# Gathers ahead of both scatter-adds: the order of GpSimd's transfers in the loops over the experts' tiles

## The chip, the core and the metric

The kernel runs on one core of one Trainium2 chip. The metric is the device time of one execution in microseconds (us). PE is TensorE, DVE is VectorE, ACT is ScalarE, POOL is GpSimd and SP is SyncE; a line number such as L700 is a line of the kernel before.

## What is computed

A block of a network on 4 × 1024 tokens of width 256: a gated recurrence with its projections, and then a mixture of 8 experts of which each token uses two. Both are modulated by rows that are computed from a small condition `c`; one of them, `gb`, gates the experts' result. The part that matters here, cut from the reference:

```python
gate_scores = softmax(x @ Wg + bg)
topk_scores, topk_idx = top_k(gate_scores, 2)
combine_w = einsum(topk_scores / sum(topk_scores), one_hot(topk_idx, 8))
for e in range(8):
    h = gelu(x @ W1[e] + b1[e])
    y = h @ W2[e] + b2[e]
    output = output + y * combine_w[..., e:e + 1]
x = x + gb * output
```

## The kernel before, in words

The recurrence's part comes first. While it runs, each token's row is sent to two places of a table in HBM, `disp_x`, one per chosen expert, so that an expert finds its tokens as consecutive rows. The experts then work on tiles of 256 rows (a full tile, `parts == 2`) or of 128 rows (a half tile, `parts == 1`). Eight full tiles with a fixed program come first (the early tiles here, L717 on); the rest is run in loops whose counts are known only at run time (L745 on, one expert after the other), and a last full tile stands behind the loops.

The five engines each run their own program, written out by hand in order, and meet at semaphores. `counter` (L332 on) keeps the wanted value of each semaphore: `due(name, by)` adds `by` to the wanted value and then waits for it, `grow` adds without a wait. In the loops the values lie in registers, and on GpSimd each `due` also bumps a tick semaphore (L349).

One full tile goes as follows. SP loads the rows (`xin`). PE turns them (`turn`, L1145), ACT and DVE split them into a high and a low part (`high_rows`, `low_rows`), and DVE's `columns` (L1396) copies the rows' metadata, the token's number and the number of its gate row among them, to `xm`; ahead of that it waits for `gb_loaded`, that is for the gates `gbr` of the tile that is about to be finished, as their gather reads `xm`. PE multiplies with W1 (`layer1`, L1154, eight pieces f of 128 columns), ACT takes the gelu, DVE makes the low part `hl` (L1631), and PE multiplies with W2 (`layer2`, L1181), which needs that `hl`. `layer2` of piece 0 of a tile follows `layer1` of pieces 0 to 5. At the end of a tile DVE's `result` adds the bias (`ytmp`, L1652) and, for each half j of 128 rows, waits for the semaphore `y_sent0` or `y_sent1` (the scatter-add of the same half of the tile before has landed), writes the tokens' numbers (`tokb`, L1658) and the weighted rows (`ysb`, L1660), and bumps `y_ready`. Only then does DVE begin with `hl` of the next tile.

GpSimd's part of a tile is in `tile` (L746 on). `add(j)` (L700) scatters the 128 rows of `ysb` to the output in HBM by an accumulating indirect transfer, and `gather` (L695) fetches the gate rows of the next tile to `gbr` by two indirect transfers, once `xm` holds its metadata (`meta_copied`). The second add waits until the first has landed, and the first of the next tile until both of the tile before have:

```python
def add_first():
    due("y_ready", 1)
    due("y_sent0")
    due("y_sent1")
    add(0)

def add_second():
    due("y_sent0", 16)
    add(1)
    grow("y_sent1", 16)
```

The order in a full tile is first add, gathers, second add; in a half tile first add, gathers. In the first tile of experts 1 to 6 GpSimd also makes three pieces of the next expert's low weights (`split_low`, L291), ahead of everything else of that tile.

Of the kernel before, what the change touches and what calls it, by code (L numbers as in the profile page):

```python
# [55 lines left out]
def build(nc, x, rms, split, W_K, W_ugg, W_out, Wg, bg, W1, b1, W2, b2, c, wmod, out):  # L56
# [9 lines left out]
    with ExitStack() as ctx:  # L66
# [220 lines left out]
        def split_low(e, n, q):  # L287

            r = slice(q * 512, (q + 1) * 512)
            e.wait_ge(S["split_high1" if q < 4 else "split_high2"], 4 * n + q % 4 + 1)  # L290
            e.tensor_tensor(SL[n % 2][:, split_at(q)], wraw[n % 2][:, r], SH[n % 2][:, split_at(q)].bitcast(F32), ALU.subtract)\  # L291
                .then_inc(S["split_low1" if q < 4 else "split_low2"], 1)
# [28 lines left out]
        def more_tiles(e, rs, n, tile):  # L321
            k, half = count_of(e, rs, n)
            with e.If_ne(half, 0):
                tile(False, 1)
            with e.Fori(0, k):
                tile(False, 2)
# [5 lines left out]
        def counter(e, engine, names):  # L332

            now = dict.fromkeys(names, 0)
            then, ahead, rl = {}, {}, {}

            def grow(name, by):
                if rl:
                    e.reg_add(rl[name], rl[name], by)
                else:  # L340
                    now[name] += by

            def due(name, by=0):
                if by:
                    grow(name, by)
                if rl:
                    e.wait_ge(S[name], rl[name])
                    if engine in ("pool", "sp"):
                        e.sem_inc(S["tick_" + engine], 1)  # L349
                elif now[name]:  # L350
                    e.wait_ge(S[name], now[name])

            def to_registers():
                for name in names:
                    r = e.alloc_register(f"{engine}_{name}")
                    e.reg_mov(r, now[name])
                    rl[name] = r

            def tile_begins(i):

                if i == NE - 2:
                    then.update(now)
                if i == NE - 1:
                    for name in names:
                        n = 2 * now[name] - then[name]
                        r = e.alloc_register(f"{engine}_{name}")
                        e.reg_mov(r, n)
                        ahead[name] = (r, n)

            def loops_begin():  # L370
                for name in names:
                    r, n = ahead[name]
                    assert n == now[name]
                    rl[name] = r

            return due, grow, to_registers, tile_begins, loops_begin
# [171 lines left out]
        def pool_program(e):  # L548
# [141 lines left out]
            due, grow, to_registers, _, _ = counter(e, "pool", ("y_ready", "meta_copied", "y_sent0", "y_sent1", "gb_loaded"))  # L690

            def gather():
                due("meta_copied", 1)
                for j in range(2):
                    e.indirect_dma_start(out=gbr[:, j, :], out_offset=None, in_=modd.rearrange("b (n d) -> (b n) d", d=D),  # L695
                                         in_offset=bass.IndirectOffsetOnAxis(ap=xm[:, j, 5:6].bitcast(I32), axis=0))\
                        .then_inc(S["gb_loaded"], 16)

            def add(j):
                e.indirect_dma_start(out=out_rows, out_offset=bass.IndirectOffsetOnAxis(ap=tokb[:, j:j + 1], axis=0),  # L700
                                     in_=ysb[:, j, :], in_offset=None, compute_op=ALU.add)\
                    .then_inc(S["y_sent1" if j else "y_sent0"], 16)

            def add_first():
                due("y_ready", 1)
                due("y_sent0")
                due("y_sent1")
                add(0)
# [5 lines that stand above are left out]
# [3 lines left out]
            for i in range(NE):  # L717
                if i == 0:
                    e.wait_ge(S["x2_stored0"], 16 * (NG // 2))
                    e.wait_ge(S["x2_stored1"], 16 * (NG // 2))  # L720
                if i in (2, 3):
                    send(g - 1, i - 2)
                if i in (4, 5):
                    send(g, i - 4)
                add_first()
                if i == 0:
                    ln2_modulate_half(0)
                    ln2_modulate_half(1)
                due("y_ready", 1)
                gather()  # L730
                add_second()
# [13 lines left out]
            for n in range(E):  # L745
                def tile(first, parts):  # L746
                    if first and n + 1 < E:
                        e.wait_ge(S["split_low1"], 4 * (n + 2))
                        e.wait_ge(S["split_low2"], 4 * (n + 1) + 1)
                        for q in range(5, 8):  # L750
                            split_low(e, n + 1, q)
                    add_first()
                    if parts == 2:
                        due("y_ready", 1)
                    gather()
                    if parts == 2:
                        add_second()
                    else:
                        grow("y_sent0", 16)

                if 0 < n < E - 1:
                    tile(True, 2)
                more_tiles(e, ks, n, tile)
# [1053 lines left out]
```

## Time and profile before

| | us |
|---|---|
| median of 3 runs (lowest, highest) | 702.21 (699.34, 702.36) |
| the profiled execution's own time | 701.31 |
| its span, from first to last instruction | 699.2 |
| PE busy | 670.9 (96%) |
| DVE busy | 503.0 (72%) |
| ACT busy | 415.8 (59%) |
| POOL busy | 396.0 (57%) |

The profiled execution lies 0.9 us under the median, and 2.1 us of it lie outside of the span. Busy times of PE are modelled ends of pipelined matmuls, so that short waits can vanish in them. A transfer that GpSimd issues shows as busy only while its descriptors are made; its landing is told by the semaphore, and the chain of waits gives it as a piece of its own, named DMA, that begins with the issue.

### The profile page before, as it was taken

The numbers are of one execution on the slowest core, as the hardware profiler recorded it, in microseconds if no ns is written. First come the engines' busy times: TensorE is split into PE (matmuls) and PEld (weight loads), VectorE is DVE, ScalarE is ACT, GpSimd is POOL, SyncE is SP. The second block draws the span as 40 slices with busy tenths as digits, with TensorE's granted clock in tenths as the row PEclk, the third lists the DMA queues.
The fourth block names the chain that finished last, engine by engine and source line by source line (L and its number), as shares of the span: only waits on it lengthen the run. The fifth ranks groups of instructions, "written<-read, shape, count | busy, mean of one in ns | idle before, by whom it ended". The sixth has DMA issues, their size and how long they took to land.

```text
span 699.2 us, 16034 instructions
## 1 busy us (share of the span) xinstructions
PE 670.9 (96%) x4794; PEld 616.3 (88%) x4794; DVE 503.0 (72%) x1752; ACT 415.8 (59%) x1067; POOL 396.0 (57%) x316
## 2 busy tenths in 40 slices
PE   5799999899999999989999999999999999999994
PEld 2578888788888888989999999999999999999994
DVE  4878798999988889677765466567875576485553
ACT  4556656555564655677565576566766566474652
POOL 2065555778668476466774446446666256373534
PEclk9799999999999999999999999999999999999998
DMA  8290210313010521437554454576644645644332
GB/s 304 81 298 1 60 62 20 109 40 124 32 61 32 182 72 46 122 60 202 102 123 85 70 133 74 128 168 157 186 79 75 163 97 100 167 71 77 64 60 40
DMA packets 50219, 72.14 MB, mean 103 GB/s; under 512 B 5998, under 2 KB 42076, under 8 KB 50144
## 3 DMA queue, kind: packets, MB, share of 16 engines
q0 software_dynamic: 16384, 26.93, 21.1%
q1 hardware_dynamic: 33760, 44.32, 20.6%
q8 instruction: 34, 0.56, 0.3%
q14 instruction: 41, 0.34, 0.2%
HBM read 48.32 MB, written 23.01 MB: 102 GB/s over the span
## 4 chain that ended last, share of the span: by engine, by line
PE 76%; DVE 9%; DMA 5%; issue 4%; ACT 2%; POOL 2%; SPq 0%; DVEq 0%; POOLq 0%; ACTq 0%
PE yb L1181 24%; PE mm L1045 18%; PE mm L1154 17%; PE yb L1070 6%; PE yb L1154 2%; PE tp L1154 2%; DMA out_x<-ysb,tokb 2%; PE tp L1145 2%; DMA gbr<-mod_rows,xm 1%; PE tp L1060 1%; DVE ob L1408 1%; DMA h2all<-in_L_wmod 1%; DVE ytmp L1652 1%; DMA mb<-mod_rows 1%; ACT xnb L811 1%
## 5 line engine op out<-in xcount | busy, mean ns | idle before, releaser
L700 POOL DMA_INDIRECT out_x<-ysb,tokb x66 | 105.9, 1605 | 149.0 <-DVE ysb L1660 109.3
L967 ACT ACTIVATE hh<-mm,vT 128x256 fp32r<-128x256 f32 (+1 forms) x222 | 105.7, 476 | 118.3 <-PE mm L1154 109.9
L1181 PE MATMUL yb<-SH,hh 128*128 128x256 f32 x528 | 151.8, 288 | 1.8 <-DVE hl L1631 1.7
L1181 PE MATMUL yb<-SL,hh 128*128 128x256 f32 x528 | 147.1, 279 | 0.0
L1181 PE MATMUL yb<-SH,hl 128*128 128x256 f32 x528 | 147.1, 279 | 0.0
L1631 DVE TENSOR_TENSOR hl<-mm,hh 128x256 fp32r<-128x256 f32 (+1 forms) x222 | 88.7, 405 | 51.3 <-ACT mm L968 49.0
L1154 PE MATMUL mm<-fh,SH 128*128 128x256 f32 x396 | 111.3, 281 | 0.0
L1154 PE MATMUL mm<-fl,SH 128*128 128x256 f32 x396 | 110.2, 278 | 0.0
L1154 PE MATMUL mm<-fh,SL 128*128 128x256 f32 x396 | 110.1, 278 | 0.0
L1045 PE MATMUL mm<-xh,WH 128*128 128x512 f32 x256 | 107.5, 420 | 1.6 <-DVE xl L1387 1.4
L1181 PEld LDWEIGHTS yb<-SH,hh 128*128 128x128 f32 x528 | 99.4, 188 | 3.5 <-DVE hl L1631 3.2
L1045 PE MATMUL mm<-xl,WH 128*128 128x512 f32 x256 | 101.0, 395 | 0.0
L1045 PE MATMUL mm<-xh,WL 128*128 128x512 f32 x256 | 100.9, 394 | 0.0
L1181 PEld LDWEIGHTS yb<-SL,hh 128*128 128x128 f32 x528 | 100.1, 190 | 0.0
L968 ACT ACTIVATE mm<-mm,vT 128x256 f32<-128x256 f32 (+1 forms) x222 | 99.7, 449 | 0.0
L1181 PEld LDWEIGHTS yb<-SH,hl 128*128 128x128 f32 x528 | 99.2, 188 | 0.0
L695 POOL DMA_INDIRECT gbr<-mod_rows,xm x72 | 72.1, 1002 | 22.1 <-issue 21.6
L1154 PEld LDWEIGHTS mm<-fh,SH 128*128 128x128 f32 x396 | 74.4, 188 | 0.9 <-DVE fl L1392 0.8
L658 POOL DMA_INDIRECT disp_x<-h2all,pos x64 | 63.4, 990 | 20.6 <-issue 17.1
L1154 PEld LDWEIGHTS mm<-fl,SH 128*128 128x128 f32 x396 | 75.0, 189 | 0.0
L1154 PEld LDWEIGHTS mm<-fh,SL 128*128 128x128 f32 x396 | 74.3, 188 | 0.0
L1045 PEld LDWEIGHTS mm<-xh,WH 128*128 128x128 f32 x256 | 48.8, 191 | 13.7 <-issue 2.4
(276 smaller groups left out, 1483.2 us busy)
## 6 DMA issues: line engine op xcount, KB each, us to landing
xin<-disp_x SPq DMA_DIRECT2D x72, 132.0 KB
wraw<-in_L_ffn_W SPq DMA_DIRECT2D x8, 1024.0 KB
h2all<-in_L_ffn_W SPq DMA_DIRECT2D x8, 1024.0 KB, 5.8
xb<-in_L_attn_x SPq DMA_DIRECT2D x8, 512.0 KB, 4.5
out_x<-x2b SPq DMA_DIRECT2D x8, 512.0 KB, 4.2
mb<-mod_rows SPq DMA_DIRECT2D x3, 768.0 KB, 6.5
wraw<-in_L_attn_W_ugg SPq DMA_DIRECT2D x1, 1536.0 KB, 11.5
gbr<-mod_rows,xm POOLq DMA_INDIRECT x72, 3.8
```

Source lines behind the costliest of these rows:

```text
L658: e.indirect_dma_start(out=Xd, out_offset=bass.IndirectOffsetOnAxis(ap=p[:, j:j + 1], axis=0), in_=h2all[:, j, :], in_offset=None).then_in ...
L695: e.indirect_dma_start(out=gbr[:, j, :], out_offset=None, in_=modd.rearrange("b (n d) -> (b n) d", d=D), in_offset=bass.IndirectOffsetOnAx ...
L700: e.indirect_dma_start(out=out_rows, out_offset=bass.IndirectOffsetOnAxis(ap=tokb[:, j:j + 1], axis=0), in_=ysb[:, j, :], in_offset=None, ...
L811: i = e.activation(xnb[:, j, :], hb[g % 4][:, j, :], ACT.Copy, scale=rin[:, g % 2, j:j + 1])
L967: e.activation(hh[:, f, c_], u, ACT.Gelu_apprx_tanh, bias=bias)
L968: e.activation(u, u, ACT.Gelu_apprx_tanh, bias=bias)\
L1045: i = e.matmul(mm[q][:, :], a[:, k, c0:c0 + 128], b[g % 2][:, k, :], start=(k == 0 and t == 0), stop=(k == 1 and t == 2))
L1070: i = e.matmul(yb[j // 2][:, (j % 2) * D:(j % 2 + 1) * D], og[:, n % 2, j * 128:(j + 1) * 128], wog[(g // 2) % 2][:, hc, :], start=(hc == ...
L1145: i = e.transpose(rowsT[:, k, j * 128:(j + 1) * 128], xin[:, j, k * 128:(k + 1) * 128], ident[:, :])
L1154: i = e.matmul(bank(f, banks)[:, 0:TE], a[:, k, f * 128:(f + 1) * 128], b[:, k, :], start=(k == 0 and t == 0), stop=(k == 1 and t == 2))
L1181: i = e.matmul(yb[0][:, j * D:(j + 1) * D], a[:, f, j * 128:(j + 1) * 128], b[:, f, :], start=(f == 0 and j == 0 and t == 0), stop=(f == N ...
L1631: e.tensor_tensor(hl[:, f, w_], bank(f, banks)[:, w_], hh[:, f, w_].bitcast(F32), ALU.subtract)\
```

## The change

In the loops' `tile`, GpSimd waits at once for all of the tile's `y_ready` (two in a full tile, one in a half tile), issues the two gathers for the next tile, and then both adds, where it had issued the first add, the gathers and the second add. The early tiles and what stands behind the loops keep their order. No other engine's program is touched.

```diff
-            def add_first():
-                due("y_ready", 1)
+            def add_first(ready=1):
+                if ready:
+                    due("y_ready", 1)
                 due("y_sent0")
                 due("y_sent1")
                 add(0)
...
-                    add_first()
-                    if parts == 2:
-                        due("y_ready", 1)
+                    due("y_ready", parts)
                     gather()
+                    add_first(0)
                     if parts == 2:
                         add_second()
                     else:
```

GpSimd in the loop over an expert's full tiles, before (L339 counts in a register, L695 are the gathers, L700 the adds):

```order
L700 DMA out_x<-ysb,tokb 4096x256 [waits s_y_ready,s_y_sent0,s_y_sent1]
L339 REGISTER_ALU
L339 REGISTER_ALU [waits s_y_ready]
L695 DMA gbr<-mod_rows,xm 128x256 [waits s_meta_copied]
L695 DMA gbr<-mod_rows,xm 128x256
L339 REGISTER_ALU
L700 DMA out_x<-ysb,tokb 4096x256 [waits s_y_sent0]
```

The same loop in the changed kernel:

```order
L339 REGISTER_ALU
L339 REGISTER_ALU [waits s_y_ready]
L695 DMA gbr<-mod_rows,xm 128x256 [waits s_meta_copied]
L695 DMA gbr<-mod_rows,xm 128x256
L700 DMA out_x<-ysb,tokb 4096x256 [waits s_y_sent0,s_y_sent1]
L339 REGISTER_ALU
L700 DMA out_x<-ysb,tokb 4096x256 [waits s_y_sent0]
```

The two gathers have moved from between the adds to ahead of the first, and the wait of the second add for the first now has nothing between the two.

GpSimd at the start of an expert's first tile, where the three pieces of the next expert's low weights (L291) come first, before:

```order
L291 TENSOR_TENSOR SL<-wraw,SH 128x512 [waits s_split_high2,s_split_low2,s_split_low1]
L291 TENSOR_TENSOR SL<-wraw,SH 128x512 [waits s_split_high2] x2
L339 REGISTER_ALU
L700 DMA out_x<-ysb,tokb 4096x256 [waits s_y_ready,s_y_sent0,s_y_sent1]
L339 REGISTER_ALU
```

The same place in the changed kernel:

```order
L291 TENSOR_TENSOR SL<-wraw,SH 128x512 [waits s_split_high2,s_split_low2,s_split_low1]
L291 TENSOR_TENSOR SL<-wraw,SH 128x512 [waits s_split_high2] x2
L339 REGISTER_ALU
L339 REGISTER_ALU [waits s_y_ready]
L695 DMA gbr<-mod_rows,xm 128x256 [waits s_meta_copied]
```

The three pieces still stand ahead of all transfers of their tile; behind them the gathers come first now, and the adds after those.

## Rows read from the trace of the kernel before

**Rows 1.** The page: busy time of PE, and its granted clock in 40 slices.

```profile
PE 670.9 (96%) x4794; PEld 616.3 (88%) x4794; DVE 503.0 (72%) x1752; ACT 415.8 (59%) x1067; POOL 396.0 (57%) x316
...
PEclk9799999999999999999999999999999999999998
```

**Rows 2.** Windows: stretch and its length, busy us and count by engine, clock, DMA.

```profile
295.00:310.00 15.00, 13.14 (x116) 12.73 (x115) 11.62 (x51) 10.19 (x25) 10.28 (x8) 1.00 0.24 43
623.00:680.00 57.00, 57.00 (x497) 57.00 (x496) 31.45 (x105) 32.84 (x85) 26.30 (x21) 1.00 0.41 69
```

**Rows 3.** Chain of waits, the last expert's full tiles: start, length, what.

```profile
609.96 2.83 PE mm L1154 x24
...
648.80 0.68 PE yb L1181 x6
...
676.42 2.75 PE yb L1181 x24
```

**Rows 4.** Timeline of GpSimd, one full tile and the next add.

```profile
635.61 1.57 POOL L700 DMA_INDIRECT out_x<-ysb,tokb  x1 [4.65 <-DVE ysb L1660]
637.48 1.01 POOL L695 DMA_INDIRECT gbr<-mod_rows,xm  x1 [0.30 <-issue]
638.80 0.98 POOL L695 DMA_INDIRECT gbr<-mod_rows,xm  x1 [0.30 <-issue]
640.17 1.61 POOL L700 DMA_INDIRECT out_x<-ysb,tokb  x1 [0.39 <-issue]
647.29 1.56 POOL L700 DMA_INDIRECT out_x<-ysb,tokb  x1 [5.51 <-DVE ysb L1660]
```

**Rows 5.** Timeline of VectorE at the end of that tile.

```profile
644.75 0.69 DVE L1652 TENSOR_TENSOR ytmp<-yb,x2b 128x512 f32<-128x512 f32 x1 [1.37 <-PE yb L1181]
...
646.16 0.15 DVE L1658 TENSOR_REDUCE tokb<-tokn 128x1 int32<-128x1 int32 x1
646.34 0.48 DVE L1660 SCALAR_TENSOR_TENSOR ysb<-ytmp,wB,gbr 128x256 f32<-128x256 f32 x1
646.94 0.42 DVE L1631 TENSOR_TENSOR hl<-mm,hh 128x256 fp32r<-128x256 f32 x1
```

**Rows 6.** Line L700, 378 us to the end: issue of an add to its landing.

```profile
DMA to landing us min/median/max: 3.8/3.9/4.6
```

**Rows 7.** Chain of waits where a weight load met the adds.

```profile
545.54 0.50 DVE ysb L1660
...
547.06 6.37 DMA out_x<-ysb,tokb
...
554.26 4.59 DMA out_x<-ysb,tokb
...
558.87 0.17 DVE tokb L1658
...
559.06 0.05 DVE ysb L1660
...
559.56 0.44 DVE hl L1631
...
560.04 0.97 PE yb L1181 x6
```

**Rows 8.** Groups by form, 385 us to the end: full and half tiles on VectorE.

```profile
L1652 DVE TENSOR_TENSOR ytmp<-yb,x2b 128x512 f32<-128x512 f32 x21 | 14.5, 691 | 16.7 <-PE yb L1181 16.7
...
L1652 DVE TENSOR_TENSOR ytmp<-yb,b2e 128x512 f32<-128x512 f32 x2 | 1.4, 691 | 0.0
L1652 DVE TENSOR_TENSOR ytmp<-yb,x2b 128x256 f32<-128x256 f32 x3 | 1.3, 424 | 0.0
```

**Rows 9.** Timeline of PE: first matmul of W2 in a half tile.

```profile
427.24 0.39 PE L1181 MATMUL yb<-SH,hh 128*128 128x256 f32 x1 [0.53 <-DVE hl L1631]
```

**Rows 10.** Timeline of GpSimd in an expert's first tile.

```profile
574.88 1.62 POOL L700 DMA_INDIRECT out_x<-ysb,tokb  x1 [0.42 <-issue]
577.02 3.76 POOL L291 TENSOR_TENSOR SL<-wraw,SH 128x512 fp32r<-128x512 f32 x3 [0.52 <-issue]
582.10 1.58 POOL L700 DMA_INDIRECT out_x<-ysb,tokb  x1 [1.31 <-DVE ysb L1660]
```

**Rows 11.** Waits, 378 us to the end: us in total, times, longest.

```profile
DVE xm L1396 <- DMA gbr<-mod_rows,xm: 26.2, 16, 3.2
...
POOL out_x L700 <- DMA out_x<-ysb,tokb: 12.9, 7, 3.0
```

## The prediction

> **What bounds the kernel now.** I read the page first, then windows over the experts' loops, then the chain of waits there, and last the timelines of GpSimd and VectorE for single tiles. The page gives PE 96% of the span at a clock close to full [rows 1]. In 623 to 680 us PE is busy 57.00 of 57.00 us at granted clock 1.00, its 2.4 GHz level [rows 2]: the long runs of full tiles are bound by PE, and the time of a tile is its pitch there. The chain shows layer 1 of a tile beginning at 609.96, and layer 2 of the sixth tile from there ending at 676.42 + 2.75 = 679.17 [rows 3], so the pitch is 69.21 / 6 = 11.54 us. GpSimd sits idle 4.65 and 5.51 us ahead of a tile's first add, waiting for VectorE [rows 4]. So GpSimd is not the bound, but it is part of a loop with a length of its own, and the change is about that loop.
>
> **The loop through the adds.** Rows of half 1 may be written only when the tile before's add of half 1 has landed; that add is issued only when the add of half 0 has landed; and GpSimd begins with a tile only when VectorE has written its rows. Call Y the end of the second `ysb` of a tile (646.34 + 0.48 = 646.82 in rows 5). Before, the first add needs only the first `ysb`, and the gathers lie in the time in which that add lands: first add to second add is 640.17 − 635.61 = 4.56 us, of which the gathers cover all but 0.39 [rows 4]. The second add lands 3.9 us after its issue [rows 6], then come `tokb` and `ysb`, 0.7 us from landing to Y (558.85, which is 554.26 + 4.59, to 559.06 + 0.48 in rows 5 and 7). From one first add to the next `ysb` of half 1 that is 4.56 + 3.9 + 0.7 = 9.2 us against a pitch of 11.54, so the landing is hidden with some 2 us to spare. Where weight loads stretched it (6.37 and 4.59 us), VectorE did wait for the landing, `hl` of piece 0 came late and PE waited for it: the chain runs add, add, `tokb`, `ysb`, `hl`, PE [rows 7]. That is the path that the change lengthens.
>
> **The change part by part.** Nothing is added or removed; the two gathers of each of the loops' tiles move ahead of the first add, and with them everything that follows on GpSimd's queue.
> - Y to first gather. The trace has no gather behind such a wait. The nearest row is the first add behind the first `ysb`: from 545.54 + 0.50 to 547.06 is 1.0 us [rows 7]. The ends are 0.5 us (646.82 to 647.29 [rows 4, 5], where the wait was for the earlier `ysb`) and 1.3 us (behind L291 [rows 10]). I take 1.0, as it begins at the wait itself.
> - The two gathers: 637.48 to 638.80, then 0.98 + 0.30, together 2.6 us [rows 4]. They lay under the landing of the first add; that cover is gone, and they now stand ahead of it at their full price.
> - First to second add: 4.56 us as before, from 4.5 to 4.7. Before, it was the landing and not the gathers that ended it, so taking the gathers out of it shortens it by nothing.
> - Landing of the second add 3.9, and 0.7 from there to Y.
>
> The new loop from Y to Y is 1.0 + 2.6 + 4.56 + 3.9 + 0.7 = **12.76 us, 1.22 over PE's pitch**. VectorE then waits for `y_sent1`, everything behind it on VectorE is late (`hl` first of all), and PE waits for `hl`. The first time this is free: `hl` ends at 647.36 [rows 5], and PE wants it at 648.80 [rows 3], 1.4 us later. But this is lent, not given: a run of full tiles ends either in a half tile, whose first matmul of W2 already waits for `hl` [rows 9], or in the last add of the kernel.
>
> How often: the loops have 21 + 2 full tiles and, with one more of another form, 4 half tiles [rows 8]. Three full tiles stand ahead of a half tile. The other 20 hand over to a full tile, the last tile among them: 20 × 1.22 = **+24.4 us**.
>
> In a half tile the add of half 1 isn't in the way; rows of half 0 wait for the first add's landing, 1.0 + 2.6 + 3.8 + 0.7 = 8.1 us after Y, about where the gates came before. I put it at nothing; hidden under that wait is PE's layer 1 of the next tile, and if the cover fails it costs some 0.4 us each.
>
> The splits: in six tiles GpSimd makes L291 first. The second add is now issued 8.2 us after Y, takes 1.62, then 0.52 and 3.76 us of splits [rows 10]: they end 14.1 us after Y, and 1.3 us later the gathers begin, at 15.4 where the loop alone would have 13.76. That is 1.6 us more in the three of the six that hand over to a full tile: **+4.8 us**.
>
> Weight loads: the second add waited 12.9 us in 7 places for a landing [rows 11], some 10 us over the usual 0.4. Before, pitch to spare took most of it; in a loop with nothing to spare each costs, but the first add now begins 3 us later against loads that start ahead of Y. Between 0 and +10 I take **+4 us**, nearer to the low end for that shift.
>
> What the gathers give back: VectorE's 26.2 us of waiting for gates in 16 tiles [rows 11] mostly goes. It is worth next to nothing, since PE is full while it waits [rows 2]; the runs' own start is already counted from PE's pace.
>
> Sum: 24.4 + 4.8 + 4 = 33.2 on the profiled execution's 701.3 gives **734 us** (that execution is 0.9 under the median of 702.2). SP's loads and ACT move with their partners and add no term. PE's new idle time is 1.2 of 12.8 us in a tile, under a tenth; between 295 and 310 us it idled 1.86 of 15 at clock 1.00 [rows 2], so no loss of clock is in the sum.
>
> A rule against this size: the Trainium skill, "DMA: Bandwidth & Descriptors", section "Anatomy of one DMA — SWDGE (gpsimd) path", gives a GpSimd transfer about 2.0 us plus its bytes over 436 GB/s, some 2.3 us by estimate for 128 KB. By it, counted from the issue, the loop would be some 9.7 us and the change free. The trace has 3.9 us from the start of an issue that itself takes 1.6, so rule and row agree once the issue is added, and the row decides.
>
> **The rivals.**
> 1. *The loop stays hidden.* If gather and first add overlapped, so that the loop were under 11.5 us, the earlier gates would only take away PE's waits of about half a us behind half tiles [rows 9]: some 700 us, not slower. The point that decides is 11.54 us. Against it speaks that adds at the end of a gather keep the 0.30 us gap and land in 3.8 at least [rows 4, 6]. Chance 0.06, two thirds of it within 0.5%.
> 2. *A shorter loop.* With 0.5 us to the first gather, 4.5 between the adds and a landing of 3.8 it is 12.1 us: 20 × 0.56 = 11, splits 1 each, no price for loads: 715 us, and down to 706 if a few hand-overs are free. Chance 0.10.
> 3. *A longer loop.* With 1.3 us to the first gather, 4.7 and 3.9 it is 13.2: 33 + 5 + 10 for loads gives 749 us, or more if adds behind gathers land late. Chance 0.07.
> 4. *The change doesn't reach the loops' tiles.* The order of GpSimd's rows shows that it does: 0.01, 701 us.
>
> **How the numbers follow.** My forecast, the loop of 12.4 to 13.1 us at 720 to 746 us, has 0.76. The range of 8 in 10 goes from 714, within the second rival, to 747; outside lie half of that rival, the third, the first and the fourth. A measurement of this kernel tells about 0.5%, 3.5 us, from no change: slower is 0.76 + 0.10 + 0.07 = 0.93, the same 0.05, faster 0.02.
>
> **What would show it.** In the profile after, VectorE's `tokb` should wait for the add's landing in most full tiles, 1 us and more; the distance between second `ysb` ends in a run should be near 12.8; GpSimd's wait for `ysb` ahead of its first transfer should shrink to about 1 us; and PE should show waits for `hl`. It is wrong if the pitch stays at 11.5 (the loop is hidden), if a landing behind gathers is not near 3.8 to 3.9, or if PE's matmuls slow down in place of waiting.

## The result, and the profile after

The changed kernel takes 753.41 us (median of 10 runs, 748.38 to 756.89) against 702.87 us of the kernel before (10 runs, 699.34 to 705.26): a ratio of 1.072, with a 95% interval of 1.0688 to 1.0751. That is slower, as forecast, by 50 us where 33 were forecast, and 6 us above the range's upper end. The profiled execution took 750.62 us with a span of 748.8 us, 49.6 more than the span of before; all accounts below are made against these two spans.

The page of the changed kernel: busy time, granted clock, the chain's shares, and three groups (busy and mean ns of one, then the idle time ahead and what ended it).

```profile
PE 685.3 (92%) x4794; PEld 628.3 (84%) x4794; DVE 518.6 (69%) x1752; ACT 417.6 (56%) x1067; POOL 395.5 (53%) x316
...
PEclk9899999999999999999999989999989999999997
...
PE 55%; DMA 18%; issue 11%; DVE 9%; POOL 3%; ACT 2%; POOLq 1%; DVEq 0%; SPq 0%; ACTq 0%
...
L1181 PE MATMUL yb<-SH,hh 128*128 128x256 f32 x528 | 157.6, 298 | 31.4 <-DVE hl L1631 31.1
L700 POOL DMA_INDIRECT out_x<-ysb,tokb x66 | 106.6, 1616 | 109.8 <-DMA out_x<-ysb,tokb 78.8
...
L695 POOL DMA_INDIRECT gbr<-mod_rows,xm x72 | 71.7, 996 | 115.5 <-DVE ysb L1660 100.4
```

PE was busy for 96% of the span before [rows 1] and is for 92% now. It waits 31 us for `hl`, GpSimd waits 79 us for an add to land, and the landing of adds stands in the chain. The clock row shows two slices at 8 in the loops, where before each stood at 9 [rows 1].

The waits in 378 to 750 us of the changed kernel (us in total, times, longest) say who waits for whom:

```profile
POOL gbr L695 <- DVE ysb L1660: 100.4, 24, 8.0
POOL out_x L700 <- DMA out_x<-ysb,tokb: 74.6, 24, 3.6
...
PEld yb L1181 <- DVE hl L1631: 36.3, 27, 4.1
DVE tokb L1658 <- DMA out_x<-ysb,tokb: 34.0, 15, 5.2
...
DVE tokb L1767 <- DMA out_x<-ysb,tokb: 6.6, 2, 3.6
...
DVE xm L1396 <- DMA gbr<-mod_rows,xm: 2.0, 1, 2.0
```

Read from the bottom: VectorE's wait for gates has gone from 26.2 us [rows 11] to 2.0, as forecast, and bought nothing. In its place VectorE waits 34.0 us in 15 tiles for an add to land, in 13 of them for the second add of the tile before, and PE waits behind it. The loop through the adds has become the pitch.

One round of that loop, away from splits and weight loads, on GpSimd and then on VectorE (start, us, engine, line, operation, and in brackets the idle time ahead and what ended it):

```profile
677.21 1.02 POOL L695 DMA_INDIRECT gbr<-mod_rows,xm  x1 [4.08 <-DVE ysb L1660]
678.53 0.99 POOL L695 DMA_INDIRECT gbr<-mod_rows,xm  x1 [0.31 <-issue]
679.83 1.62 POOL L700 DMA_INDIRECT out_x<-ysb,tokb  x1 [0.30 <-issue]
684.53 1.57 POOL L700 DMA_INDIRECT out_x<-ysb,tokb  x1 [3.08 <-DMA out_x<-ysb,tokb]
690.01 1.02 POOL L695 DMA_INDIRECT gbr<-mod_rows,xm  x1 [3.91 <-DVE ysb L1660]
```

```profile
688.34 0.15 DVE L1658 TENSOR_REDUCE tokb<-tokn 128x1 int32<-128x1 int32 x1 [2.43 <-DMA out_x<-ysb,tokb]
688.52 0.48 DVE L1660 SCALAR_TENSOR_TENSOR ysb<-ytmp,wB,gbr 128x256 f32<-128x256 f32 x1
```

From Y (the end of the second `ysb`) at 689.01 to the first gather are 1.0 us; gather to first add 2.62; first add to second 4.70, now with 3.08 us of idle time where the gathers used to lie [rows 4]; second add to `tokb` 3.81; and 0.66 to Y. In the last run of full tiles Y comes at 676.21, 689.01, 701.88, 714.58 and 727.36: 12.80, 12.87, 12.70 and 12.79 us apart. The forecast for this loop was 12.76.

So the loop is right, and the 50 us must hold more than it. Taken from every Y in both traces: of the 49.6 us of span, 19 hand-overs from a full tile to a full tile have +44.8 (217.5 before, 262.3 after), the three passages from a full tile over a half tile to the next full one +3.9, the end behind the last of these tiles +3.5, and the start of the loops −2.6. The 44.8 split further:

| hand-overs | number | mean interval after | over 12.76, in all |
|---|---|---|---|
| into the first tile of experts 1 to 6 | 6 | 14.54 | 10.7 |
| the others | 13 | 13.47 | 9.2 |
| the bare loop, 19 × 12.76 − 217.5 | 19 | 12.76 | 24.9 over before |

Two readings show where the first two rows come from. This is the first tile after the splits at L291, on GpSimd, VectorE and PE:

```profile
422.22 1.58 POOL L700 DMA_INDIRECT out_x<-ysb,tokb  x1 [3.06 <-DMA out_x<-ysb,tokb]
423.26 4.28 POOL L291 TENSOR_TENSOR SL<-wraw,SH 128x512 fp32r<-128x512 f32 x3
429.40 1.01 POOL L695 DMA_INDIRECT gbr<-mod_rows,xm  x1 [1.87 <-DVE ysb L1660]
```

```profile
424.04 3.79 DVE L1660 SCALAR_TENSOR_TENSOR ysb<-ytmp,wB,gbr 128x256 f32<-128x256 f32 x1
427.75 0.14 DVE L1658 TENSOR_REDUCE tokb<-tokn 128x1 int32<-128x1 int32 x1
427.93 0.48 DVE L1660 SCALAR_TENSOR_TENSOR ysb<-ytmp,wB,gbr 128x256 f32<-128x256 f32 x1
```

```profile
428.86 0.58 PE L1181 MATMUL yb<-SH,hh 128*128 128x256 f32 x1 [3.19 <-DVE hl L1631]
```

The second add could have let the second `ysb` go at about 426.0, 3.8 us behind its issue. But the first `ysb` takes 3.79 us instead of 0.48 and ends at 427.83, just behind the last split at 427.54; in the six first tiles it takes 3.00 to 3.82 us. PE then stands still for 3.19 us. Before, the splits ran mostly ahead of `ysb`, which took 0.65 to 1.64 us in these tiles; in the same tile of the kernel before:

```profile
422.16 3.76 POOL L291 TENSOR_TENSOR SL<-wraw,SH 128x512 fp32r<-128x512 f32 x3 [0.45 <-issue]
```

```profile
425.07 1.13 DVE L1660 SCALAR_TENSOR_TENSOR ysb<-ytmp,wB,gbr 128x256 f32<-128x256 f32 x1
```

And this is a tile with a weight load beside its second add, on GpSimd, SP and VectorE:

```profile
471.60 1.57 POOL L700 DMA_INDIRECT out_x<-ysb,tokb  x1 [3.06 <-DMA out_x<-ysb,tokb]
```

```profile
471.63 0.39 SPq L391 DMA_DIRECT2D wraw<-in_L_ffn_W  x1
```

```profile
478.05 0.15 DVE L1658 TENSOR_REDUCE tokb<-tokn 128x1 int32<-128x1 int32 x1 [5.19 <-DMA out_x<-ysb,tokb]
```

SP issues the load 0.03 us behind the add, and VectorE gets the landing 6.45 us after the add's issue, not 3.8. VectorE waits 5.19 us for it, and the interval is 15.42 us.

The half tiles, which were to cost nothing, show in the windows of the changed kernel (stretch and length, busy us and count by engine, granted clock, DMA):

```profile
428.00:437.00 9.00, 8.14 (x46) 8.14 (x47) 4.39 (x20) 1.92 (x6) 3.82 (x4) 0.62 0.30 46
551.00:561.00 10.00, 9.21 (x55) 9.21 (x56) 4.79 (x21) 2.97 (x9) 4.86 (x4) 0.66 0.30 58
615.00:623.00 8.00, 8.00 (x53) 7.79 (x54) 3.84 (x18) 2.75 (x8) 3.76 (x4) 0.79 0.37 69
```

Each of these stretches begins near the end of a wait of PE of 3.1 to 3.2 us (3.19 at 428.86, 3.10 at 551.79, 3.14 at 614.97). The clock granted there is 0.62 to 0.79, between the two levels of 1.2 and 2.4 GHz: PE did 46 matmuls in the first of them, 9 us long, where in 9 us of that half tile before it did 72 at 1.00:

```profile
426.00:435.00 9.00, 8.47 (x72) 8.08 (x71) 4.07 (x20) 5.81 (x19) 5.20 (x4) 1.00 0.44 67
```

### The profile page after: what moved, and what is told of

It is laid out like the page before. It is cut to its first block, busy times and chain, and to the rows that moved or that the text cites. A ratio compares the mean times of both kernels' runs of the same rounds, so it can differ in the third digit from the quotient of the medians.

```text
span 748.8 us, 15988 instructions
## 1 busy us (share of the span) xinstructions
PE 685.3 (92%) x4794; PEld 628.3 (84%) x4794; DVE 518.6 (69%) x1752; ACT 417.6 (56%) x1067; POOL 395.5 (53%) x316
## 4 chain that ended last, share of the span: by engine, by line
PE 55%; DMA 18%; issue 11%; DVE 9%; POOL 3%; ACT 2%; POOLq 1%; DVEq 0%; SPq 0%; ACTq 0%
PE mm L1045 18%; DMA out_x<-ysb,tokb 16%; PE yb L1181 16%; PE mm L1154 8%; PE yb L1070 6%; POOL gbr L695 2%; PE tp L1145 1%; DVE ysb L1660 1%; PE yb L1154 1%; PE tp L1060 1%; DVE ytmp L1652 1%; PE tp L1154 1%; PE mm L1161 1%; DMA h2all<-in_L_wmod 1%; DVE tokb L1658 1%
## 5 line engine op out<-in xcount | busy, mean ns | idle before, releaser
L1181 PE MATMUL yb<-SH,hh 128*128 128x256 f32 x528 | 157.6, 298 | 31.4 <-DVE hl L1631 31.1
L700 POOL DMA_INDIRECT out_x<-ysb,tokb x66 | 106.6, 1616 | 109.8 <-DMA out_x<-ysb,tokb 78.8
L1181 PE MATMUL yb<-SL,hh 128*128 128x256 f32 x528 | 150.1, 284 | 0.0
L1181 PE MATMUL yb<-SH,hl 128*128 128x256 f32 x528 | 150.0, 284 | 0.0
L1181 PEld LDWEIGHTS yb<-SH,hh 128*128 128x128 f32 x528 | 102.8, 195 | 37.0 <-DVE hl L1631 36.8
L695 POOL DMA_INDIRECT gbr<-mod_rows,xm x72 | 71.7, 996 | 115.5 <-DVE ysb L1660 100.4
L1181 PEld LDWEIGHTS yb<-SL,hh 128*128 128x128 f32 x528 | 103.1, 195 | 0.0
L1181 PEld LDWEIGHTS yb<-SH,hl 128*128 128x128 f32 x528 | 102.4, 194 | 0.0
L1070 PE MATMUL yb<-wog,og 128*128 128x256 f32 x256 | 60.5, 379 | 0.0
```

The source lines that it names most:

```text
L1070: i = e.matmul(yb[j // 2][:, (j % 2) * D:(j % 2 + 1) * D], og[:, n % 2, j * 128:(j + 1) * 128], wog[(g // 2) % 2][:, hc, :], start=(hc == ...
L1181: i = e.matmul(yb[0][:, j * D:(j + 1) * D], a[:, f, j * 128:(j + 1) * 128], b[:, f, :], start=(f == 0 and j == 0 and t == 0), stop=(f == N ...
```

## The experiments

The theory after the result: the loop is 12.76 us and sets the pitch; the rest is the splits colliding with `ysb`, and the weight loads. The rivals: the loss is in what the first add waits for and not in the gathers ahead of it, or the second add itself is what matters, or the rest is general slowness. All edits are to the changed kernel, in GpSimd's `tile` of the loops unless said otherwise; `...` marks lines of an edit that aren't shown. Each median stands beside one of the kernel before on the same chip: 702.20 for the first four, 701.05 for the next four, 702.77 for the last two.

**One gather ahead, one between the adds.**

```diff
...
-                    gather()
+                    gather((0,))
                     add_first(0)
+                    gather((1,))
```

> The changed kernel with one gather moved back between the adds (gather, first add, gather, second add; the wait for both halves' rows stays ahead). Theory (a closed loop of gathers, first add, its landing, second add, its landing, VectorE's rows): the loop is one gather shorter, 12.8 - 1.3 = 11.5 us, just PE's pitch, so most of the 20 hand-overs cost nothing; first tiles still pay for GpSimd's splits that meet VectorE's rows (some 1 us each), weight loads some 3 us: 706 to 722 us. Rival (it is the merged wait for both halves' rows, or any gather ahead of the first add, that costs, all or nothing): 745 to 755 us. Rival (PE's lower granted clock makes the loss, whatever the order): near 750 us too.

Measured: 716.24 us (713.67 to 719.31), ratio 1.0207 (1.0168 to 1.0246). Intervals of tiles that aren't first ones mean 11.64, those into first tiles 13.18, where `ysb` takes 2.4 to 2.5 us. Putting one of the two gathers back takes 1.83 us off the intervals that aren't into first tiles, 1.3 of it the gather's own price [rows 4]; the rest is not told apart.

**Only the wait moved.** Gathers between the adds as before, but GpSimd waits for both halves of `ysb` at once.

```diff
                     due("y_ready", parts)
-                    gather()
                     add_first(0)
+                    gather()
```

> The changed kernel with the gathers back between the adds, but with the one wait for both halves' rows ahead of the first add: of the change only the merged wait is left. Theory of the closed loop: 1.0 + 4.6 + 3.9 + 0.7 = 10.2 us, under PE's pitch of 11.5: 701 to 707 us, no change that can be told. Rival (the merged wait itself is what costs): 745 to 755 us.

Measured: 705.84 us (703.52 to 708.61), ratio 1.0051 (1.0030 to 1.0072). The merged wait alone costs some 3.6 us by the medians, and the hand-overs into the six first tiles grow by as much in all: 12.63 us against 12.03 before, since the splits end 0.6 us later against the first `ysb`. It is the gathers, not the wait, that cost the rest of the 50.

**Small splits.** GpSimd's three pieces of a first tile made 8 columns wide.

```diff
...
-                            split_low(e, n + 1, q)
+                            split_low(e, n + 1, q, 8)
```

> The changed kernel; GpSimd's three pieces of low weights in the loops' first tiles are made over 8 columns instead of 512, so part of the low weights is left out. Theory: the splits, pushed late by the loop, meet VectorE's rows and hold them for 3.3 us in all six first tiles, 1.75 us each over the loop, and with less idling ahead of half tiles PE keeps its clock there: 753 - 10.5 - 3 = 740 us (735 to 745). Rival (my prediction's term: only the three first tiles ahead of a full tile pay, 1.6 us each): 748 us. Rival (splits are hidden): 753 us.

Measured: 746.47 us (742.23 to 748.15), ratio 1.0639 (1.0615 to 1.0664). Every first `ysb` is back at 0.48 to 0.50 us: the long `ysb` is the splits' doing. The median is above the expected 735 to 745 and nearer to the rival's 748, and the profiled execution, 742.23, is the fastest of the four, so the time alone doesn't tell the two apart. The trace does: `ysb` is free in all six first tiles, and the intervals into all six are shorter, where the rival had only three of them pay. They fall to 13.4 (13.0 to 14.0) and not to 12.8. That gap is taken up below.

**Small weight loads.** The two weight loads that the loops issue move an eighth of their bytes.

```diff
...
-                        load_w1(n + 1)
+                        load_w1(n + 1, 128)
...
-                    load_w2(n + 2)
+                    load_w2(n + 2, 1)
```

> The changed kernel; the weight loads that SP issues within the loops are cut to an eighth (W1 128 of 1024 columns, W2 one of 8 row blocks), so part of the weights is left out. Theory: the loop has no time to spare, so what a load adds to an add's landing is paid in full, 9 us in all hand-overs by the trace (two of them 2.7 and 2.9): 744 us (740 to 748). Rival (loads are absorbed, as I half took them to be): 749 us or more.

Measured: 742.13 us (740.42 to 746.29), ratio 1.0561 (1.0536 to 1.0586). Beside these loads VectorE gets the landing of a second add after 3.8 to 4.7 us, where it was 4.8 to 6.8, and the 13 hand-overs that lead to no first tile fall from 13.47 to 13.05 us each; the first tiles stay at 14.63. The loads cost some 5 to 11 us (5.5 in these intervals of the profiled execution, 11.3 by the medians).

**Both small.** The two edits above together.

> The changed kernel with both cuts at once: GpSimd's splits over 8 columns instead of 512 and SP's weight loads within the loops cut to an eighth (part of the weights is left out). Theory: only the closed loop is left, 12.8 us against a pitch of 11.5 in 20 hand-overs, and each of these intervals in the trace lies within 12.6 to 13.0: 734 us (728 to 738). If the loop were only part of the story (PE's clock, other contention), intervals over 13 stay and the time stays over 740.

Measured: 732.73 us (729.34 to 735.17), ratio 1.0432 (1.0397 to 1.0466). With both out of the way the time is what the forecast had for the whole change, which is a coincidence: the forecast had 24.4 us for the loop alone and the rest for splits and loads. And the intervals into first tiles are still 13.3 to 14.2. In this kernel the second add ahead of a first tile reads so on GpSimd, and its landing on VectorE:

```profile
425.38 1.58 POOL L701 DMA_INDIRECT out_x<-ysb,tokb  x1 [3.10 <-DMA out_x<-ysb,tokb]
426.41 1.28 POOL L292 TENSOR_TENSOR SL<-wraw,SH 128x8 fp32r<-128x8 f32 x3
```

```profile
430.06 0.15 DVE L1659 TENSOR_REDUCE tokb<-tokn 128x1 int32<-128x1 int32 x1 [2.41 <-DMA out_x<-ysb,tokb]
```

That is 4.68 us from issue to `tokb`, not 3.8, with no large load near, though SP issues the rows' load (`xin`, two of 132 KB each) 0.73 and 1.37 us behind the add. The last but one experiment takes this up.

**No second add in the loops.** VectorE's waits for that add go as well.

```diff
                     if parts == 2:
-                        add_second()
+                        due("y_sent0", 16)
...
```

> The changed kernel without the second add of the loops' full tiles, on GpSimd and in what VectorE waits for (half of the loops' result is left out); gathers still ahead of the first add, and GpSimd still waits for the first add's landing. Theory: the second add's landing closes the loop, so without it the next tile's rows wait for nothing of the tile before but the first add, 1.0 + 2.6 + 3.9 + 0.7 = 8.2 us after the last rows, and full tiles are back at PE's pitch; only the splits still meet VectorE's rows, as GpSimd begins them 8 us after those: 707 us (698 to 713). Rival (gathers ahead cost by themselves, through GpSimd's queue, contention or PE's clock): 735 to 753 us.

Measured: 713.96 us (713.71 to 715.93), ratio 1.0190 (1.0159 to 1.0221), just above the expected 698 to 713. The edit needs one wait for the last early add at the loops' start, and that is a cost of its own:

```profile
DVE hl L1631 <- DMA out_x<-ysb,tokb: 8.9, 1, 8.9
```

It happens once in 370 to 720 us. Behind it the intervals not into first tiles are 11.26 us on the mean, and those into first tiles 12.43. Without the second add's landing the loop no longer sets the pitch, with both gathers still ahead of the first add.

**The new order in half tiles alone.**

```diff
-                    due("y_ready", parts)
-                    gather()
-                    add_first(0)
+                    if parts == 1:
+                        due("y_ready", 1)
+                        gather()
+                        add_first(0)
+                    else:
+                        add_first()
+                        due("y_ready", 1)
+                        gather()
```

> The kernel before with the new order in half tiles alone (4 in the loops); full tiles keep first add, gathers, second add. Theory: no loop gets longer than PE's pitch, and the gates of the tile after a half tile come some 2 us sooner: -0.5 us, 702 us (699 to 704), no change that can be told. Rival (half tiles bear a good part of the loss): 706 us or more.

Measured: 699.56 us (12 runs, 697.69 to 701.57) against 701.05 (17 runs), ratio 0.9979 (0.9964 to 0.9994): a gain of 0.2% over the kernel before, under the half per cent that the prediction set as measurable, though the interval leaves 1 out. VectorE's wait for gates halves from [rows 11]:

```profile
DVE xm L1401 <- DMA gbr<-mod_rows,xm: 13.2, 8, 3.0
```

The three passages take 57.1 us at full clock, against 59.9 before; the 19 hand-overs from full to full tile, whose order isn't changed, have 2.2 us more in the profiled execution. A half tile has no second add, so there the earlier gates cost nothing and gain a little.

**Both adds first, gathers last.**

```diff
                     due("y_ready", parts)
-                    gather()
                     add_first(0)
...
+                    gather()
```

> The changed kernel with the gathers behind both adds (first add, second add, gathers). Theory: the adds' own loop is short (10.2 us), but the gates now close one: 1.0 + 4.6 + 1.9 + 1.3 us to the second gather's issue, 3.8 to its landing, then VectorE's metadata, bias and rows 2.3 us, 14.9 us against 11.5: 20 x 3.4 = 68 us, and some 5 us in each of three half tiles: 785 us (770 to 800). Rival (only what stands ahead of the first add costs): 702 to 710 us.

Measured: 796.72 us (794.68 to 797.59), ratio 1.1358 (1.1322 to 1.1393). Here the gates close the loop. In 378 to 800 us:

```profile
DVE xm L1396 <- DMA gbr<-mod_rows,xm: 120.2, 25, 7.7
```

So neither end of a full tile is a good place for the gathers: between the adds they lie under a landing that must be waited for in any case.

**Both small, and the splits between a first tile's adds.** To tell why the second add ahead of a first tile lands late.

```diff
...
+                    if mine and parts == 2:
+                        splits()
                     if parts == 2:
                         add_second()
```

> This leaves work out as the run before it with small splits and small loads did: GpSimd's three splits are 8 columns wide, and the loops' weight loads an eighth; now the three small splits of a first tile also stand between its two adds, not ahead of the tile. Open is why the second add ahead of those splits lands after 4.7 to 5.0 us (425.38 to 430.06, 485.33 to 490.28) and not 3.8 to 3.9 as elsewhere. Theory A, GpSimd's work right behind an add delays it: the second adds ahead of first tiles now land after 3.8 to 3.9, their intervals fall from 13.3-14.2 to about 12.8, and the first add, which now has the splits behind it, lands 0.9 to 1.2 us later instead, so that the interval one tile later grows by as much; the time stays at 732 (728 to 737). Theory B, SP's loads issued beside the add delay it: the second add ahead of a first tile still lands after 4.3 to 5.2 us, the first add as before at 4.7 from add to add, and the time stays at 732 too. The landings tell them apart, not the time.

Measured: 728.88 us (727.64 to 731.72), ratio 1.0387 (1.0358 to 1.0416). GpSimd and VectorE in this kernel, the second add ahead of a first tile, then the first tile with the splits behind its first add:

```profile
423.19 1.58 POOL L701 DMA_INDIRECT out_x<-ysb,tokb  x1 [3.02 <-DMA out_x<-ysb,tokb]
431.27 1.62 POOL L701 DMA_INDIRECT out_x<-ysb,tokb  x1 [0.30 <-issue]
432.33 1.10 POOL L292 TENSOR_TENSOR SL<-wraw,SH 128x8 fp32r<-128x8 f32 x3
435.88 1.57 POOL L701 DMA_INDIRECT out_x<-ysb,tokb  x1 [2.44 <-DMA out_x<-ysb,tokb]
```

```profile
427.00 0.15 DVE L1664 TENSOR_REDUCE tokb<-tokn 128x1 int32<-128x1 int32 x1 [1.46 <-DMA out_x<-ysb,tokb]
```

This second add reaches `tokb` after 3.81 us, where it was 4.68. The six ahead of first tiles take 3.81, 3.95, 3.90, 4.20, 4.48 and 3.97 us, where with both small they took 4.68, 4.95, 5.18, 4.45, 4.35 and 5.12; the intervals into first tiles fall to 12.7 to 13.3. So the splits behind the second add, even small ones, are part of its delay, as the first theory has it, but only in four of the six. The other two stay over 4.1, as the second theory has it for all: SP issues the rows' load 0.3 to 0.8 us behind all six here too, and second adds of this kernel with no such load behind them reach `tokb` after 3.7 to 3.8 us. Neither theory holds alone. And the first add with the same splits 1.06 us behind it is hardly late: 4.61 us to the second add here, 4.93 at most in the six.

The kernel in which only the wait moved narrows it. There the full splits begin 1.06 to 1.13 us behind the second add ahead of a first tile, and the rows' load follows 2.4 us or more behind that add. All six of these adds land after 3.8 to 3.9 us; the first of them, on GpSimd, with its landing:

```profile
423.58 1.62 POOL L700 DMA_INDIRECT out_x<-ysb,tokb  x1 [0.30 <-issue]
424.64 4.33 POOL L291 TENSOR_TENSOR SL<-wraw,SH 128x512 fp32r<-128x512 f32 x3
```

```profile
DMA to landing us min/median/max: 3.9/3.9/3.9
```

So splits alone don't delay an add. The six late ones of the kernel with both small have splits 1.0 us behind them and a rows' load 0.4 to 0.7 us behind them; the first adds here have splits too, but no rows' load within 2.7 us. That it takes both together is a guess: no run moved the rows' load, and in the kernel with small splits alone one add with both behind it landed after 3.92 us.

The time was to stay and came out lower, 1.0387 against 1.0432. The two intervals overlap, and the spans, 7.5 us apart, are of the slowest execution of the one kernel and the fastest of the other, so the fall isn't certain.

**Full splits between a first tile's adds.** The same edit to the changed kernel, with nothing left out.

> The changed kernel with GpSimd's three full splits of a first tile between that tile's two adds, where it otherwise idles 3.06 us. Theory, the splits' cost is their collision with the first ysb: that ysb is back at 0.48 us in all six, and the intervals into first tiles fall to 12.8-13.8; but the splits begin 1.04 us behind the first add, last 3.8 to 4.3 and are followed by 1.3 us to the next issue, so that the second add is issued 6.1 to 6.6 us after the first instead of 4.7 and the interval one tile later grows by 1.4 to 1.9 us. In sum about nothing: 753 (747 to 758). Rival, the time on GpSimd's queue is not what counts and the collision alone is: about 6 x 1.75 = 10 us less, 743.

Measured: 747.38 us (746.29 to 750.11), ratio 1.0643 (1.0613 to 1.0673), at the low edge of what the theory gave, and above the rival's 743. GpSimd in a first tile:

```profile
433.49 1.62 POOL L700 DMA_INDIRECT out_x<-ysb,tokb  x1 [0.30 <-issue]
434.57 4.36 POOL L291 TENSOR_TENSOR SL<-wraw,SH 128x512 fp32r<-128x512 f32 x3
439.09 1.57 POOL L700 DMA_INDIRECT out_x<-ysb,tokb  x1 [0.17 <-issue]
```

The intervals into first tiles fall from 14.54 to 13.26, 7.7 us in all, as their `ysb` is free again. The second add now comes 5.6 us behind the first, 0.9 later than without splits but earlier than the 6.1 that I had expected, since its issue follows the last split after 0.17 us and not 1.3; the three full tiles directly behind a first one grow by 0.2 to 0.5 us only. In the half tiles, which come directly behind the other three, `ysb` now is the one held, for 1.36 to 1.72 us. The rest of the gain is lost in tiles beside weight loads, which are 0.4 to 1.3 us longer than in the changed kernel; why, I didn't pursue. So the result lies between the two: the collision is the greater part of the splits' price, and this place for them isn't free either.

## Why the prediction came out as it did

**Right: the mechanism and its bare size.** The loop is closed by the second add's landing, the waits moved to `tokb`, then `hl`, then PE, as the prediction had it. Without the second add's landing nearly all of the longer intervals is gone (221.0 us over the 19 hand-overs, against 217.5 before); with one gather ahead the loss is just over a quarter. One of the signs that it named was wrong: GpSimd's wait for `ysb` was to shrink to about 1 us, and it is 3.9 to 4.1. The sum itself would have told: from the end of the second add's issue there are 2.2 us to the landing, 0.7 to Y and 1.0 to the gather. The bare loop is 24.9 us over 19 hand-overs, against 24.4 forecast over 20. The cleanest case, with small splits and loads out of the way, has 12.92 us a hand-over and a span 26.7 us over before.

The rule that the prediction had weighed, of the Trainium skill, "DMA: Bandwidth & Descriptors", section "Anatomy of one DMA — SWDGE (gpsimd) path", would have had the change free when counted from the issue; the landing behind gathers is 3.8 us from the issue's start, as in [rows 6], and the loop is as long as the row made it.

**Wrong: the splits.** The step was "1.6 us more in the three of the six that hand over to a full tile: +4.8 us". It measured +10.7, in all six. The step took the splits as time on GpSimd's queue that delays the gathers. In fact GpSimd has time for them: in the first tile its gathers wait 1.87 us for `ysb` behind the splits. What they do is hold VectorE's `ysb`, for as long as they last, because they stand behind a second add that now comes late in the tile, so that they begin 0.8 to 1.6 us ahead of the first `ysb`. The small splits show it: `ysb` is at 0.48 us and 7.0 of the 10.7 us are gone; the other 3.7 fit the second adds ahead of these tiles, which there land after 3.92 to 5.12 us, some 3.6 us more in all than six times 3.81. That the step's 1.6 us a tile is near the 1.8 measured is chance: the gathers do begin 15.5 us after Y (429.40 behind 413.92), where the step had 15.4, but they wait for the held `ysb` and not for the splits. And as Y itself is late, `hl` is late for the half tiles behind three of them too, which the step had left out. The Trainium skill, "SBUF — State Buffer", section "🔬 SBUF: two separate sides", says that VectorE and GpSimd share a pair of ports as an exclusive lock, which the one that starts first holds, also between a VectorE instruction with two SBUF inputs and a GpSimd one that reads SBUF. The rows agree, with `ysb` as the instruction that has to wait (424.04 to 427.83, and the splits from 423.26 to 427.54), through the rest of three instructions and not of one. The trace of before could have told: `ysb` was already at up to 1.64 us in first tiles, and the prediction has no row on it.

**Wrong in size: the weight loads.** "Between 0 and +10 I take +4 us, nearer to the low end for that shift." The hand-overs not into first tiles have 9.2 us over the loop, of which the small loads take out 5.5 and both edits together 7.4. The reason for the low end was that the adds would come later against loads that start ahead of Y. But the loads move as well: SP issues them when the next tile's metadata is there, and the second add comes at that same time (471.60 and 471.63). The bound was right, the choice in it was not: at 471.60 the landing is 2.64 us late and the interval 2.66 us over 12.76, so the load's delay is paid in full there.

**Wrong: the clock and the half tiles.** "No loss of clock is in the sum", by the mean of 1.2 us of idle time per tile, and half tiles "at nothing". The idle time isn't spread evenly. Three times PE stands still for 3.1 to 3.2 us just ahead of a half tile, and the clock in the stretch that follows is 0.62, 0.66 and 0.79. The clock fell in three full tiles as well, behind waits of 3.83, 3.95 and 2.33 us (0.83 over the 10 us from 479, from 510 and from 663); what that costs lies in the hand-overs above and isn't told apart. In the kernel with small splits between the adds, PE waits 1.4 to 2.0 us in the same places and the clock is 1.00:

```profile
427.00:436.00 9.00, 7.83 (x65) 7.64 (x66) 5.25 (x23) 4.89 (x16) 4.28 (x7) 1.00 0.32 49
537.00:546.00 9.00, 8.22 (x68) 8.03 (x69) 4.75 (x22) 4.53 (x13) 4.33 (x7) 1.00 0.34 64
595.00:604.00 9.00, 7.76 (x64) 7.57 (x65) 4.91 (x22) 4.35 (x14) 4.13 (x6) 1.00 0.35 65
```

There the three passages take 57.3 us, against 59.9 before and 63.8 in the changed kernel: the half tiles could have given some 2.6 us back, and lose 3.9. I take the lower clock for most of these 6.5 us, but no run changed the clock alone, and where the line lies is not shown: with small splits only, waits of 1.84, 2.06 and 2.17 us were followed by 1.00, 0.81 and 0.81.

**Wrong in size, a little: the last tile.** It was counted as one more hand-over of 1.22 us. The end behind the loops' last full tile grew by 3.5, since the last full tile's rows now wait 3.6 us for the loop's adds (L1767 in the waits), and this remains in every run with the gathers ahead of both adds.

In short, the sum held the loop and missed what happens at that loop's seams: 24.9 + 10.7 + 9.2 + 3.9 + 3.5 − 2.6 = 49.6 us. The last term is an earlier start of the loops. 1.8 us of it stand already at the Y of the first early tile (296.39 against 298.18), whose program isn't changed, and the start varies by some us between these kernels; what makes it vary is not explained. Rival 3 came nearest by its time, 749, but by other means: its loop of 13.2 us doesn't exist in the trace.

## What to carry to other kernels

Before changing a loop through several engines, add the loop up and compare it with the pitch; here that gave 12.7 to 12.9 us where 12.76 was forecast. Then go round the loop once more with the shifted times, and ask at each seam what now runs beside what: helpers that were harmless in one place (splits of weights, loads, a half tile) cost half of the loss here, though nothing waited for their own results. Work that fits under a wait that is there anyway belongs in it, and the same gathers that cost 50 us ahead of two adds gain 1.5 us ahead of one.

## What the runs showed of the hardware that was not expected

- Three GpSimd subtractions in a row, 4.28 us long, stretched one VectorE instruction of 0.48 us to 3.79 us; it ended 0.29 us behind the last of them.
- An indirect add of 128 rows landed after 3.8 us by itself, and after 6.45 us beside a load of 1 MB issued 0.03 us behind it.
- Three GpSimd subtractions of together 4.33 us, begun 1.06 us behind an indirect add, left its landing at 3.9 us with no rows' load beside it. With two loads of 132 KB issued 0.4 to 1.4 us behind the add and three subtractions of 1.28 us, adds reached `tokb` after 4.35 to 5.18 us; with the loads but without the subtractions after 3.81 to 4.48.
- Behind 3.1 to 3.2 us in which PE stood still, the granted clock was 0.62, 0.66 and 0.79 for the next 8 to 10 us; in the stretch behind the first (437 to 449 us) it was back at 1.00.
